# A four-layer graph network on one core: left-over columns ordered by tile, their scatters moved among the gathers

## The edit

Groups are ordered by triple of tiles (the high-numbered tiles first) in place of by round. As a triple's last group is five groups back, its tiles are scattered among the gathers of later groups; only the last triples are scattered after all groups. The steps at which groups are due are shared out over columns and scatters together, from step 50 to 615 in every layer. Before its gathers each group also waits until TensorE has finished the products of the step 12 ahead of the group's own.

```diff
-LEAD = [g for g in COL_GROUPS if g[1] >= HALF][:14]
-COL_GROUPS = LEAD + [g for g in COL_GROUPS if g not in LEAD]
+TRIPLES = [t for t in range(0, RT, GC) if t >= HALF] + [t for t in range(0, RT, GC) if t < HALF]
+COL_GROUPS = [g for t in TRIPLES for g in BY_ROUND if g[1] == t]
+LEAD = [g for g in COL_GROUPS if g[1] >= HALF]
+
+ENDS = {t: max(k for k, g in enumerate(COL_GROUPS) if g[1] == t) for t in TRIPLES}
+FINISHED = {g: [t for t in TRIPLES if ENDS[t] + RING_G == g] for g in range(len(COL_GROUPS))}
+LATE = [t for t in TRIPLES if ENDS[t] + RING_G >= len(COL_GROUPS)]
+
+def due_steps(first, last):
+    made, steps = 0, []
+    for g, (_, _, w) in enumerate(COL_GROUPS):
+        made += w + sum(min(GC, RT - t) for t in FINISHED[g])
+        steps.append(first + made * (last - first) // (STATIC + RT))
+    return steps
...
-COL_SPANS = [(64, 584), (56, 574)]
+COL_SPAN = (50, 615)
+AHEAD = 12
...
+                steps = due_steps(*COL_SPAN)
                 for g, (r, t, w) in enumerate(COL_GROUPS):
                     b = g % RING_G
                     wait(pool, "joined", l * NG + g + 1)
+                    wait(pool, "g_ready", l * (NCH * TILES) + steps[g] - AHEAD)
+                    for t0 in FINISHED[g]:
+                        for k in range(t0, min(t0 + GC, RT)):
+                            scatter(k, "lf_sc")
                     for k in range(w):
                         c = (t + k) * PAY + r
                         nc.gpsimd.indirect_dma_start(ring[:, b * GC + k, :], None, table,
                                                      bass.IndirectOffsetOnAxis(ap=lists[:, c:c + 1], axis=0)).then_inc(col_g[b], 16)
                 wait(pool, "joined", (l + 1) * NG + RING_G)
+                for t0 in LATE:
+                    for k in range(t0, min(t0 + GC, RT)):
+                        scatter(k, "lf_sc")
+                wait(pool, "lf_sc", (l + 1) * (16 * RT))
...
-                for t in range(RT):
-                    nc.gpsimd.indirect_dma_start(left, bass.IndirectOffsetOnAxis(ap=lists[:, t * PAY + D:t * PAY + D + 1], axis=0),
-                                                 acc3[:, t, :], None).then_inc(S["lf_sc"], 16)
-                wait(pool, "lf_sc", (l + 1) * (16 * RT))
...
-                    done, due = 0, {}
-                    for g, (_, _, w) in enumerate(COL_GROUPS):
-                        done += w
-                        k = first + done * (last - first) // STATIC
+                    due = {}
+                    for g, k in enumerate(due_steps(first, last)):
                         for part in range(3):
                             due.setdefault(k + part, []).append((g, part))
```

More of the change, by code:

```diff
@@ L101 @@
 BY_ROUND = [(r, t, min(GC, WIDTH[r] - t)) for r in range(ROUNDS) for t in range(0, WIDTH[r], GC)]
-SPREAD = [(k + 0.5) / len(part) for part in ([g for g in BY_ROUND if g[2] > 1], [g for g in BY_ROUND if g[2] == 1])
-          for k in range(len(part))]
-COL_GROUPS = [g for _, g in sorted(zip(SPREAD, sorted(BY_ROUND, key=lambda g: g[2] == 1)))]
-LEAD = [g for g in COL_GROUPS if g[1] >= HALF][:14]
-COL_GROUPS = LEAD + [g for g in COL_GROUPS if g not in LEAD]
+TRIPLES = [t for t in range(0, RT, GC) if t >= HALF] + [t for t in range(0, RT, GC) if t < HALF]
[10 more added lines that the diff above has]
+    return steps
 SLOT_COLS = [sum(w for _, _, w in COL_GROUPS[b::RING_G]) for b in range(RING_G)]
-COL_SPANS = [(64, 584), (56, 574)]
+COL_SPAN = (50, 615)
+AHEAD = 12
 REST = RT * ROUND
@@ L330, in build @@
             "kb_done big_v big_ready big_next big_found big_rows big_added big_reset "
-            "gathered listed own_done paid idx_ready summed added tops masked joined lf_sc "
+            "gathered listed own_done paid idx_ready summed added tops masked joined lf_sc lf_rest lf_more settled "
             "t_ps t_used mq_ready sq_done x_ready agg_a agg_v at_ps at_ev u_ps hu_done ht_ps hut_ev fin_v shift "
@@ L768, in _, with scatter, scatter_again @@
                 NG = len(COL_GROUPS)
+                def scatter(t, landed):
+                    nc.gpsimd.indirect_dma_start(left, bass.IndirectOffsetOnAxis(ap=lists[:, t * PAY + D:t * PAY + D + 1], axis=0),
+                                                 acc3[:, t, :], None).then_inc(S[landed], 16)
+                def scatter_again(landed):
+                    for t in range(RT):
+                        scatter(t, landed)
+                    wait(pool, landed, (l + 1) * (16 * RT))
+                steps = due_steps(*COL_SPAN)
                 for g, (r, t, w) in enumerate(COL_GROUPS):
@@ L782, in _ @@
                     wait(pool, "added", (l + 1) * rest + RT + 1)
+                    scatter_again("lf_rest")
+                pool.sem_inc(S["settled"])
                 with pool.If(more > 0):
@@ L798, in _ @@
                             pool.sem_inc(S["big_reset"])
-                    pool.sem_inc(S["passed"])
-                for t in range(RT):
-                    nc.gpsimd.indirect_dma_start(left, bass.IndirectOffsetOnAxis(ap=lists[:, t * PAY + D:t * PAY + D + 1], axis=0),
-                                                 acc3[:, t, :], None).then_inc(S["lf_sc"], 16)
-                wait(pool, "lf_sc", (l + 1) * (16 * RT))
+                    wait(pool, "big_added", (l * more + more) * (BIG_TILES * ROUND) + 1)
+                    scatter_again("lf_more")
                 for g in range(5):
@@ L1139, in further_rounds @@
             def further_rounds(l):
+                wait(dve, "settled", l + 1)
                 nc.vector.memset(kb, float(ROUND)).then_inc(S["kb_done"], 1)
@@ L1259, in columns_past_the_plan @@
                     wait(dve, "joined", (l + 1) * NG + RING_G)
+                    wait(dve, "lf_sc", (l + 1) * (16 * RT))
                     with dve.Fori(0, ROUND) as q:
@@ L1349, in dense @@
                         close_chunk(c)
-                dense(0 if numbers else l * (NCH * TILES), COL_SPANS[0 if numbers else 1])
+                dense(0 if numbers else l * (NCH * TILES), COL_SPAN)
             def node_part(l):
```

## The computation

```python
def _pna_layer(h, src, dst, ...):
    msg = concatenate([h[src], h[dst]], axis=1) @ WM + bM
    s = segment_sum(msg, dst);  mean = s / deg
    mean_sq = segment_sum(msg * msg, dst) / deg
    var = relu(mean_sq - mean * mean);  std = sqrt(var + 1e-30)
    mx = segment_max(msg, dst);  mn = segment_min(msg, dst)
    agg = concatenate([mean, mx, mn, std, var, s], axis=1)
    h_neigh = concatenate([agg, agg * amp, agg * att], axis=1)
    hu = concatenate([h, h_neigh], axis=1) @ WU + bU
    hm = leaky_relu(batchnorm(hu / sqrt(n)) @ Wmix + bmix)
    return relu(batchnorm(hm + h)) + h
```

## Where the time went without the edit

| | before |
|---|---|
| time, median of 3 runs | 4340.06 us (4339.94 to 4345.0) |
| profiled execution: time / span | 4337.99 / 4336.0 us |
| PE busy | 3785.3 us (87%) |
| DVE busy | 3583.1 us (83%) |
| POOL busy | 2227.9 us (51%) |
| chain that ended last | PE 58%, DVE 6%, issue 5%, DMA 1%, ACT 1% |

### One profiled run, no edit

The page is one execution under the profiler, slowest core; times in us unless marked ns, Lnnn a source line. Parts: engine busy times, 40 slices in busy tenths (PEclk is TensorE's granted clock), DMA queues, the critical chain, the costliest instruction groups (busy, mean ns, idle before and its releaser), DMA issues.

```text
span 4336.0 us, 68028 instructions
## 1 busy us (share of the span) xinstructions
PE 3785.3 (87%) x19240; PEld 2009.8 (46%) x19240; DVE 3583.1 (83%) x7813; ACT 464.3 (11%) x1342; POOL 2227.9 (51%) x2241
## 2 busy tenths in 40 slices
PE   0065999999978999999967999999977999999976
PEld 0022444444465444444465444444465444444465
DVE  7698899999777888889677789888667789889666
ACT  3002000000034000000034000000034000000033
POOL 6303677777601477766501477666600377676600
PEclk9997999999998999999998999999998999999998
DMA  6004999999941555555631455555641455555640
GB/s 192 14 1 114 257 255 257 254 253 252 286 148 58 145 151 155 156 157 154 209 96 54 136 152 158 154 155 153 201 119 37 135 153 157 157 150 155 193 144 31
DMA packets 302945, 667.69 MB, mean 154 GB/s; under 512 B 82191, under 2 KB 180677, under 8 KB 302435
## 3 DMA queue, kind: packets, MB, share of 16 engines
q1 hardware_dynamic: 187524, 417.27, 32.4%
q0 software_dynamic: 81280, 191.65, 17.3%
q10 hardware_dynamic: 33884, 56.20, 4.0%
HBM read 517.17 MB, written 151.72 MB: 154 GB/s over the span
## 4 chain that ended last, share of the span: by engine, by line
PE 58%; DVE 6%; issue 5%; DMA 1%; ACT 1%; DVEq 0%; ACTq 0%
PE bank L1588 28%; PE bank L1595 27%; PE bank L1669 1%; DMA dense_d<-scr 1%; DVE bigbuf L1421 1%; DVE aggb L1406 1%; DVE bigbuf L1397 1%; PE bank L1570 1%; DVE rows L1422 1%; DVE rows L1393 0%; PE bank L1702 0%; PE bank L1656 0%; DVEq L351 0%; DVE rows L1392 0%; DVE aggb L1402 0%
## 5 line engine op out<-in xcount | busy, mean ns | idle before, releaser
L774 POOL DMA_INDIRECT rows<-table,lists x1828 | 1818.0, 995 | 934.7 <-issue 509.6
L1588 PE MATMUL bank<-RE,split 126*128 126x482 bf16 x7800 | 2016.6, 368 | 40.8 <-DVE scr L1238 19.7
L1595 PE MATMUL bank<-RE,split 125*128 125x482 bf16 x7800 | 2015.5, 367 | 0.0
L1238 DVE TENSOR_TENSOR scr<-scr,bank 128x482 f32<-128x482 f32 x2496 | 1620.3, 654 | 375.0 <-PE bank L1588 290.4
L1588 PEld LDWEIGHTS bank<-RE,split 126*128 126x128 bf16 x7800 | 757.6, 97 | 883.3 <-issue 25.4
L1595 PEld LDWEIGHTS bank<-RE,split 125*128 125x128 bf16 x7800 | 759.1, 97 | 841.8 <-issue 12.7
L539 ACT COPY scr<-bank 128x482 f32<-128x482 f32 x52 | 29.2, 561 | 3142.9 <-PE bank L1595 3142.9
L1295 DVE SCALAR_TENSOR_TENSOR rows<-CNT,rows 128x384 f32<-128x384 f32 (+2 forms) x664 | 344.6, 519 | 0.0
L1300 DVE TENSOR_TENSOR accL<-accL,rows 128x384 f32<-128x384 f32 (+2 forms) x664 | 344.2, 518 | 0.0
L1669 PE MATMUL bank<-W,rows 128*125 128x192 f32 x1200 | 244.7, 341 | 66.4 <-ACT rows L649 64.9
L763 POOL MEMSET accL<- 128x3328 f32 x4 | 11.5, 2877 | 539.1 <-DVE hT L1481 537.8
(11 more groups left out here) (268 smaller groups left out, 2257.6 us busy)
## 6 DMA issues: line engine op xcount, KB each, us to landing
RE<-ohd SPq DMA_DIRECT2D x395, 593.1 KB
RE<-vd SPq DMA_DIRECT2D x130, 593.1 KB
ohd<-RE SPq DMA_DIRECT2D x130, 593.1 KB
rows<-table,lists POOLq DMA_INDIRECT x1828
dense_d<-scr ACTq DMA_DIRECT2D x104, 241.0 KB, 5.3
accL<-left POOLq DMA_DIRECT2D x40, 625.0 KB, 21.1
split<-dense_d ACTq DMA_DIRECT2D x16, 750.0 KB, 10.8
table<-accL SPq DMA_DIRECT2D x36, 250.0 KB
```

Source lines behind the costliest of these rows:

```text
L774: nc.gpsimd.indirect_dma_start(ring[:, b * GC + k, :], None, table, bass.IndirectOffsetOnAxis(ap=lists[:, c:c + 1], axis=0)).then_inc(col_ ...
L1238: nc.vector.tensor_tensor(accM[k % 2], accM[k % 2], G[k % RING][:, 0:CH], ALU.max).then_inc(S["g_used"], 1)
L1588: ins = nc.tensor.matmul(G[k % RING][:, 0:CH], split[0:NP + 1, ORDER[k], q, 0:2 * D], columns_of(k, NP + 1), start=q == 0, stop=q == 2)
L1595: ins = nc.tensor.matmul(SB[:, 0:CH], split[0:NP, ORDER[k], q, D:3 * D], columns_of(k, NP), start=k == 0 and q == 0, stop=k == TILES - 1 a ...
```

## Timing with the edit

Run time went up by 0.52%.

The changed kernel takes 4362.85 us in the median (4358.55 to 4374.29, 8 runs) against 4341.08 us for the kernel before (4338.61 to 4345.0, 8 runs): a ratio of 1.0052, 95% interval 1.0041 to 1.0063. It is about 22 us slower. The profiled execution took 4362.32 us, its span is 4360.2 us.

A forecast was written before the change was run, and what follows sets the result against it. TensorE was taken to bound the dense stages, leaving only the seams to gain: 20 us from three layers and perhaps 8 from the first, less 8 for one-column groups, sum -20 us, so 4320 us, range 4298 to 4345.

The forecast's parts named there:

- TensorE bounds the dense stages: Dense stages of layers two to four: TensorE is busy 60.00 of 60 us, so only the seam behind can buy time.
- The last dense store waits for the loads of the left-over sums: Seams after three layers: with earlier loads the store lands in 8 us, giving 6 to 7 us each, 20 in all.
- In the first layer the loads start some 22 us earlier: End of the first layer: loads some 22 us earlier give perhaps 8 us, as DMA is near full there.
- One-column groups in a row cost 2 us a layer: Gathers of every layer: 16 one-column groups in a row, five slots in flight, cost 2 us a layer, 8 in all.
- The strongest way to slower: Every layer: narrow groups and held gathers stall TensorE by 10 us, stores land no sooner, 4380 us; any slowdown had 0.18.

## Review

### Why the prediction was wrong

The prediction was 4320 us, a gain of 20 us, in a range of 4298 to 4345; the kernel took 4362.85. **The main cause of the slowdown is in the first layer alone: the loads of the left-over sums, moved forward, delayed the last two loads of the numbers that VectorE compares to build the one-hot matrix (waits of 14.3 and 24.0 us), and beside it twelve one-column groups in a row emptied the ring of gathers.** The first made the last of the layer's 13 chunks 94.3 us long in place of 74.7, the second gave 14.7 us more in its other chunks. With the loads held until the last compare the kernel took 4342.68 us; with the narrow groups set apart, 4349.28; with both, 4327.55.

- *TensorE bounds the dense stages, and only the seam (from a layer's last chunk through the node part to the next layer's first) can gain.* Right for layers two to four: 734.2 us in layer two before and after, and 2.7 and 2.3 us more in layers three and four, which went away when the groups no longer waited for TensorE's products. For the first layer I had read that VectorE was at 59.49 of 60 us and DMA at 0.96, and put no cost on it; there the waits of VectorE reached TensorE, in layer two they did not.
- *The last dense store waits for the loads of the left-over sums; earlier loads shorten it from about 15 to 8 us.* Right in direction, too large in size. In layer two the loads went out 35.7 us ahead of the dense stage's last copy in place of 20.4, yet the store's wait fell only from 15.84 to 12.11 us; in layer three from 16.79 to 13.50, in layer four from 14.02 to 12.77. Seams two and three and the end gave 10.5 us in all, where I had put 20. The loads of the dense results and of the one-hot matrix run there too; which of them holds the store now was not tried.
- *In the first layer the loads start some 22 us earlier, a gain of perhaps 8 us.* This step failed. They started 33.8 us into the last chunk in place of 60.4, so 26.7 us earlier in the stage, and the seam even gained 9.9 us. But I counted only what the loads had stood in the way of, and not what they now shared the DMA engines with: 6.25 MB put to DMA engines already at 0.89 to 0.96, while two loads of numbers with TensorE's next steps behind them had still to land, one issued 4.3 us before and one 0.7 us after the first of the ten. The last of these took 46.46 us on the chain of waits. With the loads held until after the last compare, that load was there 12.7 us after its issue, the same chunk took 61.1 us and the seam went back to 219.0, near the 220.8 of before. The seam's gain was thus paid for in the stall, during which the loads drained.
- *One-column groups in a row cost 2 us a layer.* Right that they cost, wrong in size and place: 14.7 us in the first layer, nothing in layer two, whose chunks are 61.2 us throughout. I priced VectorE's instructions; what counted was the depth of the prefetch. The kernel before had spread its narrow groups evenly among the wide ones, and the change took that out. The ring holds five groups, fifteen columns at three to a group, but only five when each holds one. The gather behind the longest wait was issued at 770.02 and landed 8.8 us later, which is seven steps, where a ring of one-column groups reaches five steps ahead. VectorE thus caught up with GpSimd and waited 5.27 and 4.77 us for a gather to land, the DMA share fell to 0.63, and after the gaps the granted clock of TensorE was 0.78 over 20 us, a mix of its 2.4 and 1.2 GHz levels. In layer two, with VectorE at 53 of 60 us, such waits were about 1 us and TensorE did not notice. Without the groups' wait for TensorE's products the excess stayed (18.6 us), so the ring and not that wait set it. VectorE's own instructions are crowded in such a row too (about 1.0 us a column against 0.6 in a wide group); setting the groups apart takes both away, so the two are not priced apart, but in the two long waits VectorE stood idle.
- *The strongest way to slower: narrow groups, and gathers held to 12 steps ahead of their use by the wait for TensorE's products, stall TensorE by 10 us in each layer, 4380 us.* The narrow groups did, in one layer of four; the wait for the products cost about 5 us in layers three and four together. That loads moved forward would block others was no part of it.

The Trainium skill's page "DMA: Bandwidth & Descriptors", section "Queues, rings and completion order", says that each DMA engine takes turns between the queues that have work, packet by packet, and its section "SWDGE vs HWDGE vs iDMA" says that transfers started by different engines end up on the same 16 DMA engines. The trace agrees with the sharing: with the ten loads of GpSimd beside it, a load issued by SyncE took 46.46 us, and 12.7 us with them held back; the turns themselves no run here shows.

Still open: 5.4 us ahead of the first chunk's end. They lie in waits of the compares for numbers ahead of the first gather, before anything that the change moves has run; the one trace of each of the five changed kernels shows 5 to 10 us there, the executions of one kernel differ by as much, and no run separated it.

### What to carry to other kernels

When a transfer is moved forward, look up what will then be in flight beside it. Here 6.25 MB, put beside two loads of 593 KB that the critical stream needed while the DMA engines were 0.89 to 0.96 busy, cost 19.6 us in that stretch and gave 9.9 at the place they left; holding them until that stream's last consumer had run took the cost away. A ring counted in groups has a depth counted in what the groups carry, so narrow groups belong among wide ones. And cost such a change stage by stage: the layer with VectorE at 59.49 of 60 us and the DMA engines at 0.96 paid nearly all of the loss here, while the other three lost at most 2.7 us in their dense stages.

### What the runs showed of the hardware

The price of the two stalls in the first layer's last chunk was larger than the idle time: the chunk was 33.2 us longer than with the loads of the left-over sums held back, and TensorE's two gaps make 29.3 of them. On the chain of waits the three matmuls behind the gap of 19.57 us took 1.39 us, and three of them took 0.61 us again a few steps later. TensorE had idled 9.77 and 19.57 us, and the granted clock of the stretches there fell to 0.80, 0.67 and 0.75 (mean of the 2.4 and 1.2 GHz levels); with the loads held back it stayed at 1.00 to the end of the chunk. Busy time by stretch, the changed kernel and then the one with the loads held back:

```profile
1164.00:1180.00 16.00, 16.00 (x80) 7.62 (x79) 15.12 (x31) 0.35 (x1) 5.28 (x5) 1.00 0.96 264
1180.00:1200.00 20.00, 20.00 (x100) 9.50 (x98) 14.51 (x26) 0.00 (x0) 5.99 (x8) 1.00 0.89 265
1200.00:1220.00 20.00, 10.23 (x48) 4.55 (x46) 4.53 (x8) 0.00 (x0) 2.81 (x6) 0.80 1.03 301
1220.00:1240.00 20.00, 6.66 (x27) 2.75 (x25) 0.76 (x2) 0.00 (x0) 0.00 (x0) 0.67 0.99 282
1240.00:1259.00 19.00, 11.89 (x50) 5.35 (x51) 9.51 (x15) 0.56 (x1) 0.00 (x0) 0.75 0.31 97
```

```profile
1200.00:1220.00 20.00, 20.00 (x100) 9.50 (x99) 11.88 (x19) 0.00 (x0) 0.00 (x0) 1.00 0.91 286
1220.00:1227.00 7.00, 7.00 (x36) 3.32 (x35) 4.89 (x8) 0.00 (x0) 5.28 (x10) 1.00 0.99 372
```

The DMA engines moved 282 to 301 GB/s at a share of 0.99 to 1.03 in the two stalled stretches, against 264 and 265 GB/s from 1164 to 1200 us. TensorE thus stood still while the DMA engines moved more than before; the two loads that VectorE waited for, 593 KB each, were at most 1.2 of some 11.7 MB in these 40 us.
